# A transformer block on eight cores: the bound on the QKV weights by ScalarE, and another order of the second group's statistics

**Trace summary.** How to read it: one execution, slowest core, us unless ns; L and a number is a source line. 1 busy time by engine, 2 the same in 40 slices (tenths; PEclk the granted TensorE clock), 3 DMA queues, 4 the chain that set the end, 5 groups by cost and what they waited for, 6 DMA issues and landing times.

```text
span 117.5 us, 2750 instructions; the slowest of 8 cores (116.8 to 117.9 us)
## 1 busy us (share of the span) xinstructions
PE 96.8 (82%) x954; PEld 79.7 (68%) x954; DVE 88.6 (75%) x222; ACT 81.2 (69%) x168; POOL 69.9 (59%) x79
## 2 busy tenths in 40 slices
PE   6970886997899999999968799996999999986500
PEld 6960674886399599489846798984887777764300
DVE  0017999999898695589659844469889999899991
ACT  3001557686287487258999679998889898969740
POOL 7004589899829408034080002988189999999781
PEclk9999679999999999999999999999999999999996
DMA  2999999999999999998100000000000000000004
GB/s 43 194 269 286 302 360 204 211 241 211 176 170 160 178 168 187 181 171 152 37 0 0 6 0 0 0 0 8 0 0 0 6 3 0 0 0 0 3 24 155
DMA packets 6285, 12.05 MB, mean 103 GB/s; under 512 B 256, under 2 KB 2944, under 8 KB 6144
## 3 DMA queue, kind: packets, MB, share of 16 engines
q0 software_dynamic: 2224, 5.51, 29.3%
q1 hardware_dynamic: 3088, 5.24, 15.6%
q10 hardware_dynamic: 960, 1.14, 3.8%
HBM read 16.87 MB, written 0.52 MB: 148 GB/s over the span
## 4 chain that ended last, share of the span: by engine, by line
PE 36%; DVE 25%; ACT 16%; issue 10%; DMA 8%; POOL 2%; DVEq 0%; ACTq 0%; POOLq 0%
PE bank L1103 17%; DMA wqkv<-wqkv 8%; PE bank L1013 7%; DVE bn L695 5%; PE bank L1040 5%; ACT y_part L529 4%; PE bank L977 4%; DVE u L761 3%; DVE xnT L720 3%; ACT L544 2%; DVE ysum L761 2%; ACT p L607 2%; ACT bank L609 2%; DVE g L761 2%; DVE absmax L793 1%
## 5 line engine op out<-in xcount | busy, mean ns | idle before, releaser
L385 POOL TENSOR_TENSOR ysum<-ysum,y_part 128x1024 f32<-128x1024 f32 (+1 forms) x12 | 25.5, 2124 | 12.1 <-ACT y_part L529 11.1
L1103 PE MATMUL bank<-xnT,gate_up 128*128 128x256 f16 x224 | 30.7, 272 | 2.0 <-ACT y_part L529 0.7
L1103 PEld LDWEIGHTS bank<-xnT,gate_up 128*128 128x128 f16 x224 | 20.6, 97 | 7.1 <-DVE u L761 2.2
L761 DVE SCALAR_TENSOR_TENSOR g<-bank,gate_dq,g 128x256 f32<-128x256 f32 x37 | 17.7, 478 | 7.8 <-PE bank L1103 4.6
L529 ACT ACTIVATE y_part<-bank,down_dq 128x256 f32<-128x256 f32 x42 | 17.3, 492 | 2.1 <-PE bank L1103 2.1
L761 DVE SCALAR_TENSOR_TENSOR u<-bank,up_dq,u 128x256 f32<-128x256 f32 x37 | 17.5, 473 | 0.0
L1103 PE MATMUL bank<-h,down 128*128 128x256 f16 x112 | 16.0, 272 | 1.8 <-DVE ysum L761 0.7
L695 DVE BATCH_NORM_STATS2 bn<-x_rows 128x6 f32<-128x512 f32 x16 | 10.0, 676 | 8.3 <-DMA x_rows<-x 8.3
L1013 PE MATMUL bank<-xnT,wqkv 128*128 128x256 f16 (+1 forms) x72 | 12.7, 326 | 1.7 <-POOL wqkv L341 1.0
L1103 PEld LDWEIGHTS bank<-h,down 128*128 128x128 f16 x112 | 10.4, 97 | 4.8 <-DVE ysum L761 1.6
L977 PE MATMUL bank<-ident,x_rows 128*128 128x128 f32 x64 | 9.2, 286 | 5.4 <-POOL x_rows L326 4.7
(11 more groups left out here) (119 smaller groups left out, 179.4 us busy)
## 6 DMA issues: line engine op xcount, KB each, us to landing
x_rows<-x SPq DMA_DIRECT2D x3, 1024.0 KB, 18.0
gate_up<-gate_up_q POOLq DMA_DIRECT2D x1, 2560.0 KB, 31.4
down<-down_q POOLq DMA_DIRECT2D x1, 1792.0 KB, 33.0
x_rows<-x SPq DMA_DIRECT2D x2, 512.0 KB, 9.4
gate_up<-gate_up_q POOLq DMA_DIRECT2D x1, 1024.0 KB, 19.1
wqkv<-wqkv ACTq DMA_DIRECT2D x1, 768.0 KB, 10.0
x_res<-xT SPq DMA_DIRECT2D x1, 512.0 KB, 25.6
wo<-wo SPq DMA_DIRECT2D x1, 256.0 KB, 21.1
```

What stands on the lines that cost most here:

```text
L385: nc.gpsimd.tensor_tensor(ysum[:, js[0]:], ysum[:, js[0]:], y_part[:, tile % Y_RING, js[0]:], ALU.add).then_inc(s["y_added"], 1)
L761: nc.vector.scalar_tensor_tensor(dst, ffn_out(item), scale, dst, ALU.mult, ALU.add).then_inc(s["dve_drained"], 1)
L1103: last = nc.tensor.matmul(ffn_out(item), w, moving, start=(part == 0), stop=(part == 1))
```

**Timings so far.**

- time, median of 3: 119.86 us (119.71 to 120.33)
- the profiled execution's own time: 119.76 us
- spans of its cores: 116.8 to 117.9 us
- VectorE, busy share 8 to 12 us: 84%
- TensorE, busy share 8 to 12 us: 0%
- TensorE, busy share 20.5 to 30 us: 82%
- TensorE, busy share 30 to 48 us: 98%
- TensorE, busy share 48 to 75 us: 92%
- TensorE, busy share 75 to 118 us: 76%

**Task.**

```python
xn = layernorm(x)                                  # x: 2048 x 512
q, k, v = split(xn @ Wqkv + bqkv)                  # one head, 128 wide
s = softmax(q @ k.T / sqrt(128)) @ v @ Wo + bo
Wg, Wu, Wd = (q4 * scale per group of 128 for gate, up, down)    # inner 1792
f = (silu(xn @ Wg.T) * (xn @ Wu.T)) @ Wd.T
out = x + s * silu(f)
```

**Change tried.** The largest absolute value of the QKV weights in each partition was taken by VectorE. Now ScalarE takes the sum of their squares (scaled by 2^-40), and after the maximum over the partitions VectorE halves the bits of that number as an integer and adds a constant, which gives about its root. VectorE takes all statistics of the second group of rows before the small maxima of the other scales, and the first of two xn_lo of the first group before the bound is spread. GpSimd normalises tile 1, which ScalarE did, and issues the first transfer of gate and up weights after the second group instead of ahead of it. TensorE waits for both the maxima and the squares before it turns them.

```diff
@@ -37,7 +37,7 @@
 
 GROUPS = ((0, 2), (2, 4), (4, 8), (8, 12), (12, 16))
 NG = len(GROUPS)
-ACT_NORMALISES = (1, 3, 6, 10, 14)
+ACT_NORMALISES = (3, 6, 10, 14)
 POOL_NORMALISES = tuple(t for t in range(ROWS // P) if t not in ACT_NORMALISES)
 KP = RT // 2
 PAIRS = OT // 2
@@ -60,6 +60,8 @@
 FFN_L1 = 4096.0
 SCALE_BITS = float((127 + 14 + 127) << 23)
 INVERSE_BITS = float((127 + 127) << 23)
+SQUARE_EXP = -40
+ROOT_BITS = float((127 << 22) + (-SQUARE_EXP << 23))
 
 SPLITS = ((0, 0), (0, 1), (1, 0))
 POOL_LAST, DVE_LAST = (0, 1), (2, 3)
@@ -180,6 +182,7 @@
         shift_less = sb("shift_less", [P, 1], F32)
         attn_unscale = sb("attn_unscale", [P, 1], F32)
         act_warm = sb("act_warm", [P, 1], F32)
+        w_squares = sb("w_squares", [P, HT * 3 * D], BF16)
 
         xnT = sb("xnT", [P, 2, HT, ROWS], F16)
         bn6 = sb("bn6", [P, RT, 6], F32)
@@ -402,8 +405,8 @@
                                             ).then_inc(s["gu_added"], 1)
 
             normalise_group(0)
+            normalise_group(1)
             load_weights(gate_up16[:, :, first], gate_up_q[:, :, first], "gate_up_landed")
-            normalise_group(1)
             load_weights(gate_up16[:, :, rest], gate_up_q[:, :, rest], "gate_up_rest_landed")
             scale_w(0)
             scale_w(2)
@@ -558,11 +561,15 @@
                 for t in tiles_of(c)[first:last]:
                     xn_hi(t)
 
+            act.wait_ge(s["weights_landed"], 16)
+            nc.scalar.activation(w_squares[:], wqkv32[:].rearrange("p i f -> p (i f)"), ACT.Square,
+                                 scale=2.0 ** SQUARE_EXP, accum_out=absmax[:, 0:1]
+                                 ).then_inc(s["squares_ready"], 1)
+            xn_hi_group(0, 0, 1)
             normalise(ACT_NORMALISES[0])
-            xn_hi_group(0, 0, 2)
+            xn_hi_group(0, 1, 2)
             act.wait_ge(s["fit_ready"], 1)
             w_hi(1)
-            normalise(ACT_NORMALISES[1])
             xn_hi_group(1, 0, 1)
             w_hi(0)
             xn_hi_group(1, 1, 2)
@@ -571,7 +578,7 @@
             store_k_hi(0)
             store_k32(0)
             store_q()
-            normalise(ACT_NORMALISES[2])
+            normalise(ACT_NORMALISES[1])
             store_v(0)
             store_k_hi(1)
             for c in range(2, NG):
@@ -586,7 +593,7 @@
                 if c == 4:
                     drain_early(4)
                 if c + 1 < NG:
-                    normalise(ACT_NORMALISES[c + 1])
+                    normalise(ACT_NORMALISES[c])
                 store_v(c - 1)
                 store_k_hi(c)
             store_k32(NG - 1)
@@ -789,31 +796,30 @@
 
             statistics(0)
 
-            dve.wait_ge(s["weights_landed"], 16)
-            nc.vector.reduce_max(absmax[:, 0:1], wqkv32[:], AX_XY, apply_absolute_value=True)
+            statistics(1)
             dve.wait_ge(s["scales_landed"], 16)
             nc.vector.reduce_max(absmax[:, 1:2], bqkv_col, AX_X, apply_absolute_value=True)
             nc.vector.reduce_max(absmax[:, 2:3], gate_col, AX_XY, apply_absolute_value=True)
             nc.vector.reduce_max(absmax[:, 3:4], up_col, AX_XY, apply_absolute_value=True
                                  ).then_inc(s["absmax_ready"], 1)
-            row_statistics(1, 0, 1)
 
             dve.wait_ge(s["absmax_turned"], 1)
             nc.vector.reduce_max(row_max[:], turned_ps[0:4, :], AX_X).then_inc(s["row_max_ready"], 1)
             dve.wait_ge(s["row_max_ready"], 1)
             nc.vector.tensor_scalar(row_diag[:], ident[0:4, 0:4], row_max[:, 0:1], None, ALU.mult
                                     ).then_inc(s["row_diag_ready"], 1)
-            row_statistics(1, 1, 2)
-            moments(1)
+            xn_lo(0, 0, 1)
             dve.wait_ge(s["absmax_spread"], 1)
-            chain(nc.vector.tensor_copy(absmax_all[:], spread_ps))
+            nc.vector.tensor_copy(absmax_all[:, 1:4], spread_ps[:, 1:4])
+            chain(nc.vector.tensor_scalar(absmax_all[:, 0:1].bitcast(I32), spread_ps[:, 0:1].bitcast(I32), 0.5,
+                                          ROOT_BITS, ALU.mult, ALU.add))
             nc.vector.tensor_scalar(bound[:, 2:3], absmax_all[:, 2:3], absmax_all[:, 3:4],
                                     FFN_L1 * FFN_L1, ALU.mult, ALU.mult)
             nc.vector.tensor_copy(bound[:, 0:1], absmax_all[:, 0:1])
             chain(nc.vector.scalar_tensor_tensor(bound[:, 1:2], absmax_all[:, 0:1], QKV_L1,
                                                  absmax_all[:, 1:2], ALU.mult, ALU.add))
             powers_of_two(slice(0, 3)).then_inc(s["fit_ready"], 1)
-            xn_lo(0)
+            xn_lo(0, 1, 2)
             wk_lo()
             dve.wait_ge(s["fit_ready"], 1)
             chain(nc.vector.tensor_scalar(unfit[:, 0:3].bitcast(I32), fit[:, 0:3].bitcast(I32), -1.0,
@@ -986,6 +992,7 @@
             def turn_absmax():
 
                 pe.wait_ge(s["absmax_ready"], 1)
+                pe.wait_ge(s["squares_ready"], 1)
                 nc.tensor.transpose(turned_ps[0:4, :], absmax[:, 0:4], ident[:]
                                     ).then_inc(s["absmax_turned"], 1)
 
```

More of the change, by code:

```diff
@@ L226, in build @@
         names = """weights_landed wo_landed scales_landed residual_landed gate_up_landed gate_up_rest_landed
-            down_landed out_stored ident_zeroed ident_ready ones_ready v_ones_ready consts_ready absmax_ready absmax_turned row_max_ready row_diag_ready absmax_spread wo_absmax_ready wo_absmax_turned wo_max_ready wo_absmax_spread fit_ready wo_fit_ready w_scaled w_hi_ready wk_ready wqv_ready
+            down_landed out_stored ident_zeroed ident_ready ones_ready v_ones_ready consts_ready absmax_ready squares_ready absmax_turned row_max_ready row_diag_ready absmax_spread wo_absmax_ready wo_absmax_turned wo_max_ready wo_absmax_spread fit_ready wo_fit_ready w_scaled w_hi_ready wk_ready wqv_ready
             wo_hi_ready wo_ready qkv_scales_ready scales_ready stats_ready moments_ready var_ready mul_ready half_ready
```

**Forecast.** The prediction took VectorE to bound the chain of waits between 14 and 30 us, until TensorE becomes dense. It added 0.4 us on VectorE's chain to 119.86 us, giving 120.3 us, range 119.3 to 121.2.

**Effect.** The kernel now needs 2.1% more time.

| | before | after |
|---|---|---|
| time, median | 120.03 us (119.71 to 120.33, 4 runs) | 122.44 us (121.84 to 123.31, 4 runs) |
| ratio after / before | | 1.0207 (95% interval 1.0167 to 1.0246) |
| the profiled execution's own time | 119.76 us | 121.84 us |
| spans of its cores | 116.8 to 117.9 us | 118.2 to 119.7 us |

What follows compares the result with a forecast made beforehand.

Steps and rivals of the forecast that it cites:

- The freed time becomes a wait: On VectorE, the 1.75 us freed by removing the maximum becomes waiting for the second group's x, with VectorE free from 10.1.
- It lands near 11.9: The second group's x, issued near 1.2 us and taking about 10.7, lands near 11.9 us.
- Fit at about 17.0, 0.6 later: After the last small maximum at about 14.2 us, turning, row_diag and spread bring fit to about 17.0, against 16.35 before.
- Part is won back, 0.4 us on VectorE's chain: First xn_lo runs during the wait, so the K weights' split ends near 18.95 us against 18.58: 0.4 us later.
- A delay of VectorE should reach the end nearly whole: Between 14 and 30 us the chain runs almost only over VectorE, so its delay there reaches the end nearly whole.
- Side terms: ScalarE's squares (1.7 us from 10.45) finish before needed; gate and up weights, issued 3 us later, land just before 35 us.
- the 0.9 us forecast: TensorE stands about 0.9 us, as turning the maxima comes between its first two transposes.
- 118.9 us if the second group lands by 10.3: On cores that set the end, VectorE loses its 1.75 us, fit comes about 1 us sooner; chance of faster 0.20.

**Why the prediction was right or wrong.**

**The measured outcome and its main cause.** The change made the kernel 2.07% slower (120.03 to 122.44 us). The cause is the order of the work, not the arithmetic. The second group's statistics now stand ahead of the small maxima, so that the bound on the weights, and everything behind it, waits for the second group of x. With the squares kept and the orders of VectorE, ScalarE and GpSimd's transfer issues put back, the kernel took 1.0007 of the time before (0.9984 to 1.0030). VectorE's order put back alone brought the end of fit from 17.27 to 15.36 us in the mean over the cores, and the ratio from 1.0207 to 1.0078. With ScalarE's order put back as well it was 1.0086, and with GpSimd's first transfer issue also back between the first two groups it was 1.0007. That last 0.8% shows only where the bound is early, and is no part of the 2.07% by itself: from the end of fit to the start of the third group's statistics the changed kernel took 2.82 us, the kernel before 2.72, and the kernel with only VectorE's order put back 3.45.

**Why taking the maximum off VectorE won nothing.** Before, the maximum did lie on the chain of six cores. With the squares on ScalarE and the old orders, the chain began on seven of eight cores with the small columns of scales, whose last maximum ended at 11.2 to 13.1 us, against 12.1 to 12.8 before. The forecast had no term for the landing of these columns, and it took its rows from core 2, the one core on which the chain before began with the first group of x.

**"The freed time becomes a wait": right.** The forecast said that VectorE, free at 10.1 us, would stand for the second group's x. It stood 2.56 us on core 2. With the 1.75 us maximum put back on VectorE in the new order the kernel took 122.14 us (1.0140 of the time before), no more than the changed one.

**"It lands near 11.9": too early.** It was worked out from the landing times of one core in one execution. On core 2 the x was there at 12.67 us, 0.8 later, and over the eight cores its statistics began between 11.27 and 12.70 us. Once a wait for a transfer is on the chain of every core, the slowest core is one on which it lands late, and 11.9 was a middling landing. That the times after also spread more (121.84 to 123.31 against 119.71 to 120.33) fits this, but was not tested by itself.

**"Fit at about 17.0, 0.6 later": the term that was mis-sized.** Fit (the powers of two, on which the scaling of the weights waits) ended at 17.92 us on core 2, 1.57 later, and 1.49 later in the mean over the cores. Of the 0.92 us by which 17.0 was missed, 0.80 is the landing. From there to the last small maximum it took 2.13 us and not the 2.3 of the sum, and from that to the end of fit 3.09 us and not 2.8, as TensorE turns the maxima, makes the second tile's transposes and only then spreads them.

**"Part is won back, 0.4 us on VectorE's chain": wrong, and the step that failed in kind.** The sum let the low part of the first tile (xn_lo), hoisted into the wait for the bound, win 0.2 us. It did take 0.68 us of work out of the stretch behind fit, and yet that stretch grew from 2.72 to 2.82 us. The split of the K weights took 1.66 us instead of 1.13: GpSimd, whose two transfer issues now ended early (18.43 us on core 2), began to scale other weights at 18.47 us, just ahead of the split at 18.71; before, an issue kept it busy until 18.20 us and the split ran from 17.45 us. Core 2, the split (DVE) and GpSimd's work around it, before:

```profile
17.23 0.97 POOL L374 DMA_DIRECT2D gate_up<-gate_up_q  x1
...
17.45 1.13 DVE L736 SCALAR_TENSOR_TENSOR wqkv<-wqkv,fit 128x512 f16<-128x512 f32 x1
18.25 1.57 POOL L334 TENSOR_SCALAR wqkv<-wqkv,fit 128x512 f32<-128x512 f32 x2
```

On all eight cores the split took 1.65 to 1.66 us after and 1.12 to 1.13 before. That GpSimd's scaling is what lengthened it is read from the timelines; no run moved that scaling alone. Where it began 0.16 us behind the split, in the kernel with only the small maxima put ahead of the second group's statistics, the split took 1.40 us, and where it began only behind the split's end, with the orders of VectorE and ScalarE put back, 0.77 to 1.11 us. In the end the split ended 1.79 us later than before on core 2, where the sum had 0.4. Of these 1.4 us too much, 0.9 came with fit and 0.5 arose behind it.

The sum priced VectorE's operations one by one and had no term for what GpSimd does at the same time. Two runs show how large that term can be. With only the small maxima moved forward, the kernel took 1.0316 of the time before, as a scaling of three columns took 2.58 us under GpSimd's subtractions; with GpSimd made to wait for it, it took 0.34 us and the ratio fell to 1.0102.

The Trainium skill, page "SBUF — State Buffer", section "SBUF: two separate sides", says that GpSimd shares one port pair with VectorE, when VectorE works in a mode that takes two ports or with two inputs in SBUF, and that this pair is an exclusive lock, held for the whole instruction by whoever starts first. The trace agrees where the scaling of three columns ended with one GpSimd subtraction: with the maximum back on VectorE it ran from 20.25 to 21.19 us on core 0, and the subtraction from 20.01 to 21.16. In the 2.58 us case it differs: VectorE's operation began 0.29 us ahead of the first of two subtractions, and yet ended only 0.03 us after the second.

**"A delay of VectorE should reach the end nearly whole": right.** The 1.49 us by which fit was late in the mean were 1.50 us at the first wide K projection (31.19 against 29.69 us) and 1.8 us at the end of the mean span. Of the last 0.3 us, from fit to the end of the span, 0.1 lies ahead of the third group's statistics and 0.2 behind them; the latter is not explained by a run. The spans of the profiled executions differ by 1.8 us on the slowest core and the median times by 2.4 us, as that execution was the fastest of its four; why the other three were longer, by 0.6 to 1.2 us on their longest core, is open.

**Side terms.** The squares took 1.48 us and 0.19 us to read the sum, and ended at 12.62 us on core 2, ahead of all who needed them, as forecast. The later issue of the gate and up weights did no harm, though it came 4.35 us later and not 3: they were issued at 16.43 us on core 2 and landed 16.5 us later, and the first products with them began at 36.9 us. TensorE stood longer than the 0.9 us forecast (1.49 us ahead of the turning of the maxima), but VectorE set the pace of this stretch.

**The other side, "118.9 us if the second group lands by 10.3": not reached either.** With the statistics taken from a stand-in tile, so without that wait, fit ended 1.65 us earlier than after, but only 0.16 us earlier than before and not the 1 us of the forecast, and the kernel took 1.0106 of the time before (121.34 us). The stretch behind fit was 0.7 to 1.7 us longer on three cores than on any other, where VectorE's small operations met GpSimd. Even without the wait this order was no gain.

**What to carry to other kernels.**

Taking work off the busiest engine pays only if its next input is already there: look at when the transfer lands on the latest core, and at what now waits behind it, above all a small value on which all engines wait. Read the chain of waits of every core before counting on the time, as the next input to land may come no sooner than the work that was removed. Put such a value (here a bound) ahead of work that can wait for data. When VectorE and GpSimd both work in a stretch, lay their timelines beside one another after every move: a small VectorE operation can cost as much as the GpSimd operations that it meets, and a wait that makes GpSimd go second can be a gain.

**What the runs showed of the hardware that was not expected.**

- A VectorE operation on 128x3 elements took 0.22 us while GpSimd did nothing, 0.34 to 0.42 us while GpSimd scaled weights, 0.90 to 1.13 us beside one GpSimd subtraction, and 2.58 us when it began during a scaling with two subtractions (2.26 us together) behind it; it ended with the second of them.
- A VectorE operation on 128x3 integers took 0.15 us, and 0.66 us when GpSimd was issuing two transfers (2.00 us); it ended 0.03 us after the issues. With one issue moved away it took 0.15 us again.
- The split of the K weights, the same VectorE operation on 128x512 elements, took from 0.77 to 1.66 us in these kernels. It was longest where GpSimd's scaling of weights had started just ahead of it, and 0.77 to 1.13 us where GpSimd was issuing transfers during most of it.
